# Inverse sums by transposes, low halves on GpSimd, and a new order of work on every engine

### Which function is being tuned?

```python
def xattn(x, latents, Wq, Wkv, Wout, gm, bm, gl, bl):      # x = ctx_1024, latents = layernorm(x)
    xn, ln = layernorm(x, gm, bm), layernorm(latents, gl, bl)
    q = ln @ Wq
    k, v = split(concatenate([xn, ln], axis=-2) @ Wkv)     # 512 keys a batch, 8 heads of 64
    sim = einsum('bhid,bhjd->bhij', heads(q) / scale, heads(k))
    attn = softmax(sim - max(sim))
    return merge(einsum('bhij,bhjd->bhid', attn, heads(v))) @ Wout

def ffn(x, w1, conv_w, conv_b, w2):
    h = bit_linear(x, w1)                # act_quant(x) to 8 bit, weight_quant(w) to -1, 0, 1
    h = depthwise_conv1d(h, conv_w, conv_b)                # 3 taps along the tokens
    return bit_linear(silu(h), w2)

x = x + tanh(g_xattn[0]) * xattn(ctx_1024, layernorm(x), ...)   # x, ctx_1024: (32, 256, 512) f32
x = x + tanh(g_ffn[0]) * ffn(layernorm(x), ...)                 # hidden width 2048
```

### What was edited?

There are three parts.

1. The inverse. VectorE used to write 4 numbers per partition (`rinv`), and TensorE spread them with four products whose weights were the number broadcast over 64 columns. Now VectorE's reciprocal itself writes 256 columns, each number 64 times, into the tile `inverse`, TensorE transposes that tile in two operations, and ScalarE copies the result back into `inverse` as before. The reciprocal of a pair now waits until the output of the pair before has been scaled; TensorE had that wait earlier.

2. The low halves of the normalised inputs (`kv_lo`, four a batch, 128x512 each) are subtracted on GpSimd and not on VectorE.

3. The lists of all engines and the table USES are in a new order. Among much else, the transposes of the next batch's ctx and its normalisation come an iteration earlier, the first score product of a batch is in the iteration that projects it, the fourth group of `f1` too is one earlier, all four `hidden_scaled` of a batch stand in one iteration on GpSimd, and the projections' weights are split into halves at the head of the run, before the first ctx is used.

```diff
             def spread_inverse(b, k, pair):
-                if at(b, 0) and pair == 0:
-                    pe.wait_ge(sig.wmean_ready, 2)
                 pe.wait_ge(sig.rinv_ready, PAIRS * b + pair + 1)
-                if due(PAIRS * b + pair):
-                    pe.wait_ge(sig.o_scaled, PAIRS * b + pair)
                 for qt in range(TT):
-                    for h in range(2):
-                        mm = nc.tensor.matmul(pv_ps[DH * h:DH * h + DH, S + qt * P:S + (qt + 1) * P],
-                                              rinv[:, pair % 2, qt, h:h + 1].broadcast_to([P, DH]), identf[:, :], start=True, stop=True)
+                    mm = nc.tensor.transpose(pv_ps[:, S + qt * P:S + (qt + 1) * P], inverse[:, qt * P:(qt + 1) * P], identf[:, :])
                 mm.then_inc(sig.inverse_psum, 1)
...
             def sums_inverse(b, k, pair):
                 dve.wait_ge(sig.exp_done, 2 * (UNITS * b + 2 * pair + 2))
-                nc.vector.reciprocal(rinv[:, pair % 2, :, :], psums[:, pair % 2, :, :]).then_inc(sig.rinv_ready, 1)
+                if due(PAIRS * b + pair):
+                    dve.wait_ge(sig.o_scaled, PAIRS * b + pair)
+                nc.vector.reciprocal(inverse[:, :].rearrange("p (g o) -> p g o", o=DH),
+                                     psums[:, pair % 2, :, :].rearrange("p t h -> p (t h)").rearrange("p (g o) -> p g o", o=1).broadcast_to([P, 2 * TT, DH])) \
+                    .then_inc(sig.rinv_ready, 1)
...
-            def kv_lo(b, k, j):
-                dve.wait_ge(sig.kvT_hi, 4 * b + j + 1)
-                part, tok = j % 2, slice(S * (j // 2), S * (j // 2) + S)
-                nc.vector.tensor_tensor(kvT_l[:, 2 * part:2 * part + 2, tok], zT[:, j % 2, :, :], kvT_h[:, 2 * part:2 * part + 2, tok], ALU.subtract) \
-                    .then_inc(sig.kvT_lo, 1)
-                if at(b, 0) and j == 3:
-                    projections_lo()
...
+            def kv_lo(b, k, j):
+                pool.wait_ge(sig.kvT_hi, 4 * b + j + 1)
+                part, tok = j % 2, slice(S * (j // 2), S * (j // 2) + S)
+                nc.gpsimd.tensor_tensor(kvT_l[:, 2 * part:2 * part + 2, tok], zT[:, j % 2, :, :], kvT_h[:, 2 * part:2 * part + 2, tok], ALU.subtract) \
+                    .then_inc(sig.kvT_lo, 1)
...
             def iteration(t, par):
-                n, a, c, d, e = (batch(t, par, lag) for lag in (-1, 0, 2, 3, 4))
+                n, a, d, e = (batch(t, par, lag) for lag in (-1, 0, 3, 4))
+                if d:
+                    x1_deviation(*d)
                 if e:
-                    hidden_scaled(*e, 2)
+                    hidden_scaled(*e, 0)
                 if a:
                     x_deviation(*a)
                 if e:
+                    hidden_scaled(*e, 1)
+                    hidden_scaled(*e, 2)
                     hidden_scaled(*e, 3)
-                if c:
-                    x1_deviation(*c)
+                if a:
+                    kv_lo(*a, 0)
+                    kv_lo(*a, 1)
+                    kv_lo(*a, 2)
+                    kv_lo(*a, 3)
                 if n:
                     ctx_deviation(*n)
-                if d:
-                    hidden_scaled(*d, 0)
-                    hidden_scaled(*d, 1)
```

More of the change, by code:

```diff
@@ L262, in build @@
         USES = [
[L263 to L272, removed]
+            ("f1", 4, 3, 1, sig.u_ready, 8, 5), ("v", 2, 1, 2, sig.v_lo, 4, 3), ("v", 3, 1, 0, sig.v_lo, 4, 4),
+            ("f1", 5, 3, 2, sig.u_ready, 8, 6), ("xT", 0, 0, 0, sig.zT_ready, 8, 6), ("f2", 0, 4, 1, sig.out_ready, 2, 1),
+            ("xT", 1, 0, 2, sig.zT_ready, 8, 8), ("f1", 6, 3, 0, sig.u_ready, 8, 7), ("f2", 1, 4, 2, sig.out_ready, 2, 2),
+            ("wo", 0, 2, 0, sig.x1_ready, 2, 1), ("wo", 1, 2, 1, sig.x1_ready, 2, 2), ("f1", 7, 3, 0, sig.u_ready, 8, 8),
+            ("v", 0, 0, 2, sig.v_lo, 4, 1), ("q", 0, 0, 0, sig.q_ready, 2, 1), ("k", 0, 0, 1, sig.k_ready, 4, 1),
+            ("ctxT", 0, -1, 0, sig.zT_ready, 8, 2), ("k", 1, 0, 2, sig.k_ready, 4, 2), ("d1", 0, 2, 1, sig.dq1_ready, 1, 1),
+            ("k", 2, 0, 0, sig.k_ready, 4, 3), ("q", 1, 0, 2, sig.q_ready, 2, 2), ("k", 3, 0, 0, sig.k_ready, 4, 4),
+            ("amax", 0, 3, 1, sig.am2_ready, 1, 1), ("s2", 0, 3, 1, sig.sc2_ready, 1, 1), ("f1", 0, 2, 0, sig.u_ready, 8, 1),
+            ("f1", 1, 2, 1, sig.u_ready, 8, 2), ("v", 1, 0, 2, sig.v_lo, 4, 2), ("f1", 2, 2, 2, sig.u_ready, 8, 3),
+            ("ctxT", 1, -1, 1, sig.zT_ready, 8, 4), ("f1", 3, 2, 0, sig.u_ready, 8, 4),
         ]
@@ L291, in last_use @@
                 t, n = (t, n) if n >= 0 else (t - 1, n + len(USES))
-                if isinstance(t, int) and t < 0:
+                if isinstance(t, int) and t < FIRST:
                     return None
@@ L349, in load_residual @@
             def load_residual(b, k):
+                if at(b, 0):
+                    sp.wait_ge(sig.wT_psum, 32)
                 if due(TT * b):
@@ L389, in iteration @@
                 if c:
-                    transpose_probs(*c, 6)
-                    load_residual(*c)
-                    transpose_probs(*c, 7)
+                    transpose_probs(*c, 4)
+                    transpose_probs(*c, 5)
                 if n:
                     load_ctx(*n)
+                if c:
+                    transpose_probs(*c, 6)
+                    transpose_probs(*c, 7)
+                    load_residual(*c)
                 if b:
@@ L397, in iteration @@
                     transpose_probs(*b, 1)
+                if e:
+                    store(*e, 0)
+                if n:
+                    load_x(*n)
+                if b:
                     transpose_probs(*b, 2)
                 if e:
-                    store(*e, 0)
                     store(*e, 1)
-                if n:
-                    load_x(*n)
                 if b:
@@ L520, in ctxT @@
             def ctxT(b, k, part):
+                if at(b, 0) and part == 0:
+                    pe.wait_ge(sig.const_ready, 1)
                 pe.wait_ge(sig.ctx_normed, TT * (b + 1))
@@ L601, in iteration @@
             def iteration(t, par):
[L602 to L606, removed]
-                if c:
-                    pv(*c, 2)
-                if d:
[L610 to L615, removed]
+                n, a, b, c, d, e = (batch(t, par, lag) for lag in (-1, 0, 1, 2, 3, 4))
                 if b:
                     sim(*b, 1)
+                if d:
+                    f1(*d, 4)
+                if b:
                     v(*b, 2)
@@ L622, in iteration @@
                     v(*b, 3)
-                if e:
-                    f2(*e, 0)
                 if c:
                     pv(*c, 3)
+                if d:
+                    f1(*d, 5)
                 if b:
@@ L630, in iteration @@
                     xT(*a, 0)
-                if b:
-                    sim(*b, 3)
+                if e:
+                    f2(*e, 0)
+                if a:
+                    xT(*a, 1)
                 if d:
@@ L635, in iteration @@
                 if b:
+                    sim(*b, 3)
                     spread_inverse(*b, 0)
@@ L638, in iteration @@
                     f2(*e, 1)
+                if c:
+                    wo(*c, 0)
+                    wo(*c, 1)
                 if d:
                     f1(*d, 7)
-                if c:
-                    wo(*c, 0)
                 if a:
-                    xT(*a, 1)
-                if c:
-                    wo(*c, 1)
+                    v(*a, 0)
+                if b:
+                    pv(*b, 0)
+                if a:
+                    q(*a, 0)
                 if b:
                     sim(*b, 4)
-                    pv(*b, 0)
                 if a:
-                    v(*a, 0)
                     k(*a, 0)
@@ L654, in iteration @@
                     spread_inverse(*b, 1)
+                    sim(*b, 5)
+                if n:
+                    ctxT(*n, 0)
                 if a:
                     k(*a, 1)
-                    q(*a, 0)
                 if b:
-                    sim(*b, 5)
+                    pv(*b, 1)
+                if c:
+                    first_units(*c)
                 if a:
                     k(*a, 2)
-                if c:
-                    first_units(*c)
-                    f1(*c, 0)
+                    q(*a, 1)
+                if b:
+                    sim(*b, 6)
+                if a:
+                    k(*a, 3)
                 if d:
@@ L667, in iteration @@
                 if b:
-                    pv(*b, 1)
-                    sim(*b, 6)
+                    sim(*b, 7)
+                    spread_inverse(*b, 2)
                 if d:
@@ L677, in iteration @@
                 if b:
-                    sim(*b, 7)
+                    pv(*b, 2)
                 if a:
[L680 to L683, removed]
+                    sim(*a, 0)
+                if c:
+                    f1(*c, 2)
+                if n:
+                    ctxT(*n, 1)
```

(169 more changed lines are left out.)

67 lines of the change are left out of this document (13 added, 54 removed).

### What did one profiled run look like?

The page is one execution under the profiler, slowest core; times in us unless marked ns, Lnnn a source line. Parts: engine busy times, 40 slices in busy tenths (PEclk is TensorE's granted clock), DMA queues, the critical chain, the costliest instruction groups (busy, mean ns, idle before and its releaser), DMA issues.

```text
span 2333.0 us, 44280 instructions
## 1 busy us (share of the span) xinstructions
PE 2157.5 (92%) x14408; PEld 1196.6 (51%) x14408; DVE 2124.3 (91%) x3437; ACT 1772.6 (76%) x3306; POOL 488.9 (21%) x528
## 2 busy tenths in 40 slices
PE   3889999999999999999999999999999999999754
PEld 1445555555555555555555555555555555555431
DVE  3477999999999999999999999999999999999976
ACT  4647888887878888787888888788887888888631
POOL 1500222112122211212222112122211212221121
PEclk9899999999999999999999999999999999999976
DMA  6234344444444344435444443444344434443410
GB/s 237 70 72 104 88 95 96 106 103 97 91 107 104 80 113 99 103 81 115 96 91 102 105 106 93 94 106 102 85 108 97 109 79 114 96 105 69 95 41 18
DMA packets 612595, 225.76 MB, mean 97 GB/s; under 512 B 575456, under 2 KB 575456, under 8 KB 611808
## 3 DMA queue, kind: packets, MB, share of 16 engines
q1 hardware_dynamic: 609712, 214.00, 39.9%
q10 hardware_dynamic: 2608, 8.39, 1.0%
HBM read 62.96 MB, written 16.78 MB: 34 GB/s over the span
## 4 chain that ended last, share of the span: by engine, by line
PE 67%; DVE 16%; issue 5%; ACT 1%; DVEq 0%; DMA 0%; POOL 0%; ACTq 0%; SPq 0%; POOLq 0%
PE gen L422 11%; PE gen L424 10%; PE gen L423 10%; PE gen L598 10%; PE sim_ps L482 9%; PE gen L590 6%; PE pv_ps L507 6%; DVE late L1088 3%; DVE late L1103 2%; PE pv_ps L493 2%; DVE probs L1023 2%; PE gen L517 2%; DVE late L1107 1%; DVE nmax L1018 1%; DVE late L1097 1%
## 5 line engine op out<-in xcount | busy, mean ns | idle before, releaser
L1317 POOL TENSOR_TENSOR late<-late,sc 128x1024 f32<-128x1024 f32 x126 | 312.1, 2499 | 512.2 <-ACT sc L811 512.2
L721 ACT ACTIVATE sim_ps<-sim_ps,nmax 128x512 f32<-128x512 f32 x512 | 338.0, 661 | 78.8 <-DVE nmax L1018 78.4
L1018 DVE TENSOR_REDUCE nmax<-sim_ps 128x2 f32<-128x1024 f32 x256 | 311.2, 1216 | 34.0 <-PE sim_ps L482 32.7
L1023 DVE SCALAR_TENSOR_TENSOR probs<-sim_ps,probs 128x1024 f16<-128x1024 f32 x256 | 311.0, 1215 | 15.0 <-ACT probs L728 10.7
L800 ACT ACTIVATE late<-late,cb,cw 128x256 f32<-128x256 f32 x512 | 275.4, 596 | 45.1 <-DVE late L1097 25.7
L482 PE MATMUL sim_ps<-k,q 64*128 64x512 f32 x1024 | 294.9, 653 | 15.2 <-DVE probs L1023 15.2
L590 PE MATMUL gen<-xqT,wT 128*128 128x256 bf16 x2048 | 261.9, 277 | 36.1 <-DVE late L1097 26.1
L728 ACT ACTIVATE probs<-sim_ps 128x1024 f16<-128x1024 f32 x256 | 262.3, 1025 | 7.6 <-DMA pT<-probs 0.6
L1289 POOL TENSOR_SCALAR nve<-nmv 128x2 f32<-128x2 f32 x32 | 6.2, 193 | 1185.8 <-DVE nmv L1001 1185.8
L598 PE MATMUL gen<-wT,late 128*128 128x512 bf16 x1024 | 237.4, 386 | 14.0 <-DVE late L1088 7.9
L590 PEld LDWEIGHTS gen<-xqT,wT 128*128 128x128 bf16 x2048 | 195.6, 99 | 103.6 <-issue 47.9
(11 more groups left out here) (126 smaller groups left out, 4055.4 us busy)
## 6 DMA issues: line engine op xcount, KB each, us to landing
cin<-in_ctx SPq DMA_DIRECT2D x32, 512.0 KB, 4.1
xin<-in_x SPq DMA_DIRECT2D x32, 512.0 KB, 5.2
late<-in_x SPq DMA_DIRECT2D x32, 512.0 KB, 4.6
out<-late SPq DMA_DIRECT2D x64, 256.0 KB, 2.6
late<-in_L_ffn_w ACTq DMA_DIRECT2D x1, 4096.0 KB, 17.8
pT<-probs SPq DMA_TRANSPOSE x256, 3.8
wT<-in_L_xattn_Wkv SPq DMA_DIRECT2D x1, 2048.0 KB, 12.1
late<-in_L_ffn_w ACTq DMA_DIRECT2D x1, 2048.0 KB, 8.5
```

The costliest lines, as they stand in the source:

```text
L721: nc.scalar.activation(sim_ps[:, s % 2, h, :], sim_ps[:, s % 2, h, :], ACT.Exp, bias=nmax[:, s % 2, h:h + 1], accum_out=psums[:, s // 2 % ...
L1018: nc.vector.tensor_reduce(nmax[:, s % 2, :], sim_ps[:, s % 2, :, :], AX.X, ALU.max, negate=True).then_inc(sig.max_ready, 1)
L1023: nc.vector.scalar_tensor_tensor(low, sim_ps[:, s % 2, :, :].rearrange("p h n -> p (h n)"), P_SC, high, ALU.mult, ALU.subtract) \
L1317: nc.gpsimd.tensor_tensor(part, part, sc2[:, :].rearrange("p (o n) -> p o n", o=1).broadcast_to([P, 4, S]), ALU.mult) \
```

### How long did it take before?

| | before |
|---|---|
| time, median of 3 | 2335.74 us (2333.19 to 2337.49) |
| time of the profiled execution | 2334.82 us |
| its span | 2333.0 us |
| mean granted TensorE clock | 0.973 |
| PE busy | 2157.5 us (92%) |
| DVE busy | 2124.3 us (91%) |
| ACT busy | 1772.6 us (76%) |
| POOL busy | 488.9 us (21%) |
| chain that ended last | PE 67%, DVE 16%, issue 5% |

### What was predicted before the run?

TensorE was taken to bound the middle of the run. From 2336 us came off 42 for transposes, 10 for idle time and 10 at the ends, with some lost to new waits: 2282 us, range 2250 to 2320.

### What happened to the run time?

The kernel now needs 5.6% more time.

The changed kernel takes 2466.92 us (2464.94 to 2469.47, four runs) against 2336.61 us (2333.19 to 2337.76) of the kernel before, run beside it: 1.0565 times, 95% interval 1.0552 to 1.0578, so it is 130 us slower. The forecast was 2282 us.

The account below looks back on a forecast made before the run.

Parts of the forecast that it names:

- a reciprocal of 256 columns at 0.3 us: VectorE's four reciprocals a batch, growing from 4 to 256 columns, were estimated at 0.3 us each, 1.2 in all.
- VectorE ends 1.5 us a batch lower: VectorE, losing 2.7 us of low halves and paying 1.2 for reciprocals a batch, was to stay just behind TensorE.
- TensorE is the limit of the middle, at 66.7 us a batch: Middle of the run: TensorE busy 489 of 500 us, VectorE 482; TensorE idles 1.5 us of a 66.7 us batch.
- TensorE saves 1.3 us a batch with the transposes: Eight 128x128 transposes at 0.16 us, 1.3 a batch, were to replace spreading that cost 2.6 a batch.
- It lies on the path, 42 us: As TensorE is the limit, its 1.3 us a batch was to shorten the run by 42 us over 32 batches.
- VectorE loses 2.7 us a batch with the low halves: Four low halves of 0.68 us each were to leave VectorE every batch, 2.7 us less work.
- 1.25 estimated: GpSimd was to need about 1.25 us per 512-column low half, 5 us a batch more, off the path unless projections wait.
- The new order gains 10 us in the loop and 10 at the ends: Less TensorE idling, say 0.3 us a batch or 10 us; earlier steps at both run ends, some 10 us.
- The strongest way to a slower kernel: Projections wait for GpSimd's serial low halves, VectorE slows beside GpSimd: 2.5 us a batch, 2375 us; chance of slower 0.13.

### Why was the prediction wrong?

**The main cause: the reciprocal was priced by its neighbours and not by itself.** This is the step that failed. The prediction said 2282 us, 54 faster, and the kernel came out 130 us slower. It put a reciprocal of 256 columns at 0.3 us "by my estimate" and concluded that VectorE ends 1.5 us a batch lower. (Even by its own terms that is 2.2, if 0.3 us is the whole duration: 2.7 less 1.2, plus the 0.65 that the four old ones took.) It takes 1.742 us. From 4 to 256 columns it went from 0.162 to 1.742 us, 6.3 ns a column, where VectorE's other operations run at 1.0 (1215 ns for 1024 columns of the scores' low halves, 477 for 256 of a tap of the convolution: 738 ns for 768). Four a batch are 7.0 us instead of 0.6, so VectorE's work per batch rises from 64.9 to 70.3 us, above TensorE's 65.8, and a batch takes 73.2 us instead of 67.3; the chain that ended last went from 67% TensorE and 16% VectorE to 5% and 63%. With the reciprocal cut back to 4 columns and a plain copy of 0.32 us to spread them, and nothing else altered, the changed kernel took 2353.2 instead of 2466.9 us: 114 of the 130 us lost. With the new inverse put alone into the kernel before, and three of its four reciprocals moved behind the scaling of the pair before, that took 2475.6 us against 2336.0. Every reciprocal in the kernel before had 4 columns or fewer, all near 0.165 us whether 1, 2 or 4 wide; such a row is nearly all fixed cost and says little of the price of a column. The estimate rested on no row and should have widened the range.

The Trainium skill, page "VectorE: DVE Perf Modes", section "First, the fixed hardware budget", says that Reciprocal is run by iterative divide operations with a repeat count of 8. The traces agree in kind, a column being dearer than in other operations (6.3 ns against 1.0, a factor of 6.5); that the repeats make this factor no run here shows.

**TensorE is the limit of the middle, at 66.7 us a batch.** This was right for the kernel before (65.9 us busy of 67.3, by whole batches; 66.7 came from counting reciprocals in a window that is no whole number of batches), but only by 1 us over VectorE.

**TensorE saves 1.3 us a batch with the transposes.** Mis-sized a little: the spreading took 1.6 us instead of 2.6, so 1.0. **It lies on the path, 42 us.** This step failed. Transposes with the cheap reciprocal and copy took 45 us off TensorE's busy time, and the kernel took 2353.2 us against 2351.8 with the old products, no gain at all. The two engines stood so close that work taken from the one and put on the other changes which one is the limit: the chain that ended last was 70% TensorE with the old products and 52% VectorE with transposes and copies.

**VectorE loses 2.7 us a batch with the low halves.** Right as work (87 us), but with the low halves alone on GpSimd VectorE's busy time fell only by 31 us: some operations of VectorE that start beside one of GpSimd's stand until that one ends. With both operations, the cheap reciprocal and its copy in the old order, a copy of 0.29 us took 2.38 us when it began 0.1 us into a GpSimd operation of 2.34 us; with the low halves alone moved, the taps of 0.48 us grew by 43.5 us in all. In the stretches cut by whole batches, what VectorE's stretched operations took above the median of their group (by over 0.1 us each) adds up to 4.1 us a batch in the changed kernel, against 2.0 in the kernel before. These 2.1 us more, with the 6.3 more of the reciprocals and the 2.7 less of the low halves, give 5.7, near the 5.4 by which VectorE's work rose. The prediction had such longer operations only in its slower case, and none in its sum. The low halves on GpSimd are nonetheless a part that pays in the old order: put alone into the kernel before they made it 2325.9 instead of 2336.0 us. GpSimd took 1.29 us for one, against 1.25 estimated.

The Trainium skill, page "SBUF — State Buffer", section "SBUF: two separate sides", says that VectorE and GpSimd share a pair of ports as an exclusive lock: whichever starts first holds it for its whole instruction, and the other blocks. It says this of VectorE's operations in a two-port mode, which it says a float32 copy from SBUF to SBUF goes into, and of those with two inputs in SBUF beside a GpSimd operation that reads SBUF. By that rule the copy and the taps should end with the GpSimd operation and the others shouldn't mind it. The traces agree: the copies that stood ended 0.15 us after it (29 of 29) and the taps of one line 0.28 us (72 of 72), while none of the 23 wide reciprocals that started within such an operation took longer than the rest.

**The new order gains 10 us in the loop and 10 at the ends.** The gain at the ends was put too low, and the one in the loop had the wrong sign. Time less 32 batches fell from 183 to 125 us, 58 us less. The order's share is seen where the operations are the same: with the inverse as before and the low halves on GpSimd, a batch took 69.4 us in the new order and 67.3 in the old, 2.1 us more, 67 us a run, against 41 us less at the ends (130 and 172). Together that is 26 us more (2351.8 and 2325.9), and with the 10 that the low halves give it leaves the 16 us by which the changed kernel with the old inverse stays above the kernel before. One wait stands out in the new order: ScalarE waits for the transposed probabilities to land 28 times, 5.1 us each, and in the kernel before for 0.6 us in all. The line of the wait, in the changed kernel with the inverse as before and then in the kernel before:

```profile
ACT probs L732 <- DMA pT<-probs: 142.6, 28, 7.1
```

```profile
ACT probs L728 <- DMA pT<-probs: 0.6, 1, 0.6
```

It stands in all four kernels of the new order (130 to 143 us) and in none of the old (2.5 us at most), and with the old inverse and the new order this DMA holds 4% of the chain that ended last, against 0% before. That this wait is what makes the 2.1 us was not tried; it stays open.

**The strongest way to a slower kernel.** It was put at 2375 us and looked for the loss in GpSimd's chain of low halves. The direction came true, but its main mechanism didn't: among the 16 longest waits of TensorE and VectorE in the changed kernel none is for them. VectorE's operations did stand beside the busier GpSimd, the 2.1 us a batch above, but most of the loss came from the one operation whose price was guessed. That the kernel got slower, as this case said, was for the most part another cause.

### What carries over to other kernels?

Before an operation is widened, find what one column of that very operation costs; a row of the same operation on a few columns is only its fixed cost. A number that must be divided and then repeated should be divided once and copied, at a place where no long GpSimd operation runs beside the copy. Where two engines are within 2% of each other, moving work from the one to the other need not gain anything; and an operation that is cheap by itself can cost time at its place in a hand-laid order (the transposes with the cheap reciprocal and its copy, put into the old order with the low halves on GpSimd, took 2389 us against 2326 without them). Judge fill and drain apart from the loop: here 188 us were lost in the loop and 58 gained outside it.

### What did the runs show of the hardware?

- VectorE's reciprocal in f32: 0.16 us for 4 columns, 1.74 us for 256 (1.73 to 1.77 in all 128 of them), 6.3 ns a column. A copy of 256 columns is 0.29 us.
- Some of VectorE's operations that start beside a long one of GpSimd's do not slow down in proportion, they stand until it is done: a tap takes 0.48 us in the median and up to 2.57, a copy 0.29 and up to 2.45, and GpSimd's scaling 2.49. Others are not held up: the wide reciprocal (1.77 us at most in 128, 23 of them started within such an operation), and the maxima and low halves over the scores in PSUM (at most 1.24 us for a median of 1.22, 37 and 62 of them).
- Two 128x128 f32 transposes take less of TensorE (0.41 us a pair of heads) than four products with a 64-column broadcast number as weights (0.66 us).
